# Reordered engine queues around a gated graph recurrence, with one subtraction moved from GpSimd to VectorE

**Profile.** How to read it: one execution, slowest core, us unless ns; L and a number is a source line. 1 busy time by engine, 2 the same in 40 slices (tenths; PEclk the granted TensorE clock), 3 DMA queues, 4 the chain that set the end, 5 groups by cost and what they waited for, 6 DMA issues and landing times.

```text
span 1207.3 us, 21364 instructions
## 1 busy us (share of the span) xinstructions
PE 995.2 (82%) x6252; PEld 604.0 (50%) x6252; DVE 901.5 (75%) x2390; ACT 888.8 (74%) x2001; POOL 782.6 (65%) x875
## 2 busy tenths in 40 slices
PE   3378888899889898898979898898988898999554
PEld 2244444456445464465545564465545564556343
DVE  3536588777888778886888787887889778885834
ACT  4487778886878778887879778887868778767242
POOL 3475667775786758866587757867577756745331
PEclk9689999999999999999999999999989999999767
DMA  4123242322324242322414232322414221422101
GB/s 107 48 74 81 44 131 62 80 40 58 122 51 100 36 122 60 99 52 49 135 27 114 44 104 72 92 60 50 138 27 109 41 61 53 107 53 51 55 9 35
DMA packets 204341, 86.18 MB, mean 71 GB/s; under 512 B 140625, under 2 KB 191953, under 8 KB 204241
## 3 DMA queue, kind: packets, MB, share of 16 engines
q1 hardware_dynamic: 204240, 85.10, 28.5%
HBM read 17.90 MB, written 8.39 MB: 22 GB/s over the span
## 4 chain that ended last, share of the span: by engine, by line
PE 31%; DVE 21%; ACT 20%; issue 14%; POOL 13%; DMA 1%; SPq 0%; POOLq 0%; DVEq 0%; ACTq 0%
DVE p_n L726 3%; ACT c_s L614 3%; PE p_n L955 3%; POOL ln L336 3%; ACT r_s L560 2%; POOL d_s L449 2%; DVE st L705 2%; ACT x_pre L553 2%; PE p_n L956 2%; PE p_n L959 2%; ACT res L553 2%; PE p_a L889 2%; DVE v L845 2%; DVE p_z L744 2%; PE p_a L1055 2%
## 5 line engine op out<-in xcount | busy, mean ns | idle before, releaser
L516 POOL TENSOR_TENSOR hs_st<-h_st,hs_st 128x512 f16<-128x512 f32 x128 | 150.2, 1173 | 241.4 <-ACT hs_st L610 241.3
L726 DVE SCALAR_TENSOR_TENSOR p_n<-p_n,bias_hn,r_s 128x512 f32<-128x512 f32 x160 | 121.0, 756 | 127.0 <-ACT r_s L560 117.6
L449 POOL TENSOR_TENSOR d_s<-h_st,c_s 128x512 f32<-128x512 f32 x128 | 163.8, 1279 | 50.6 <-ACT c_s L614 50.6
L955 PE MATMUL p_n<-agg_hi,v_hi 128*128 128x512 f16 x160 | 63.0, 394 | 117.5 <-DVE p_n L726 117.0
L605 ACT ACTIVATE p_z<-p_z,bias_rz,down 128x512 f32<-128x512 f32 x160 | 118.7, 742 | 20.2 <-PE p_z L959 19.7
L560 ACT ACTIVATE r_s<-p_r,bias_rz,down 128x512 f32<-128x512 f32 x160 | 123.2, 770 | 6.2 <-PE p_r L959 3.4
L614 ACT ACTIVATE c_s<-p_n,bi,down 128x512 f32<-128x512 f32 x160 | 122.9, 768 | 0.0
L553 ACT ACTIVATE res<-res,ln 128x128 f32<-128x128 f32 x256 | 105.0, 488 | 23.2 <-POOL ln L498 15.0
L734 DVE TENSOR_TENSOR agg_lo<-p_agg,agg_hi 128x512 f16<-128x512 f32 x160 | 109.0, 681 | 9.3 <-ACT agg_hi L564 9.0
L748 DVE TENSOR_TENSOR h_st<-p_z,c_s 128x512 f32<-128x512 f32 x160 | 110.6, 692 | 5.5
L610 ACT ACTIVATE hs_st<-h_st 128x512 f16<-128x512 f32 x128 | 80.3, 627 | 46.3 <-DVE h_st L748 46.2
(11 more groups left out here) (209 smaller groups left out, 3087.3 us busy)
## 6 DMA issues: line engine op xcount, KB each, us to landing
x_in<-in_x_dram SPq DMA_DIRECT2D x32, 256.0 KB, 3.9
adj_in<-in_adj_dram SPq DMA_DIRECT2D x32, 256.0 KB, 3.0
adjT_mid<-adjT_pre SPq DMA_DIRECT2D x32, 256.0 KB, 3.1
x_post<-x_pre SPq DMA_DIRECT2D x32, 256.0 KB, 2.5
adjT_post<-adjT_mid SPq DMA_DIRECT2D x32, 256.0 KB, 3.1
out_dram<-v SPq DMA_DIRECT2D x32, 256.0 KB, 2.3
n_st<-hs_st SPq DMA_TRANSPOSE x128, 3.1
res<-in_L_gnn_weight_dram SPq DMA_DIRECT2D x1, 320.0 KB, 5.2
```

What stands on the lines that cost most here:

```text
L449: pool.tensor_tensor(d_s[:, u % 2], h_old[:, u % G], c_s[:, u % 2], ALU.subtract).then_inc(d_ready, 1)
L516: pool.tensor_tensor(hs_st[:, u % G, 1], h_st[:, u % G], hs_st[:, u % G, 0], ALU.subtract)\
L726: dve.scalar_tensor_tensor(out=p_n[t % 2][:, :], in0=p_n[t % 2][:, :], scalar=bias_hn[:, 0:1], in1=r_s[:, t % 2], op0=ALU.add, op1=ALU.mul ...
L955: pe.matmul(bank[:, :], hi, xh, start=start, stop=False, skip_group_check=onto)
```

**Old kernel.**

| what | value |
|---|---|
| median of 3 runs | 1207.43 us (1205.56 to 1211.01) |
| the profiled execution | 1209.35 us, span 1207.3 us |
| busy: PE, DVE, ACT, POOL | 995.2 (82%), 901.5 (75%), 888.8 (74%), 782.6 (65%) us |
| chain that ended last | PE 31%, DVE 21%, ACT 20%, issue 14%, POOL 13% |
| ScalarE's reset gate, first and last of 160 | 69.0 and 1125.5 us, 6.64 us apart on average |
| TensorE's wait for VectorE's product (p_n) | 117.0 us |
| ScalarE's wait for the new state (h_st) | 46.2 us |

**Reference program.**

```python
def layernorm(v): ...                                    # over d, eps 1e-5, no affine
# x, adj: [128 graphs, 128, 128]
x = layernorm(x + project(expmap0(adj @ logmap0(x))))    # norms, artanh, tanh
A, h = (adj != 0), x                                     # gated recurrence, 5 layers
for l in range(5):
    agg = A^T @ (h @ weight[l])
    gi, gh = agg @ w_ih.T + b_ih, h @ w_hh.T + b_hh
    r, z = sigmoid(i_r + h_r), sigmoid(i_z + h_z)
    n = tanh(i_n + r * h_n)
    h = (1 - z) * n + z * h
x = layernorm(x + h * nodemask)
d = adj.sum(-1) - diagonal(adj)                          # normalised graph convolution
x = layernorm(x + d^-0.5 * adj * d^-0.5 @ (x @ W.T + b))
hn = layernorm(x) * gamma + beta                         # residual block
x = layernorm(x + relu(adj @ hn @ W_rel + b_rel + hn @ W_root))
```

**Patch.** GpSimd's subtraction `h - c` is now made by VectorE, right before its multiplication by the update gate. VectorE's three operations of the state update stand directly behind the product with the reset gate and ahead of the low half of the aggregate; the two groups of statistics arithmetic (LN2, LN4) stand ahead of that product. On each engine the PRE and POST stages are put into another order, and some move by a slot. The orders in a slot, in the constants' names:

The core of the diff:

```diff
@@ -42,12 +42,12 @@
 
 
 
-PRE_IN = 1
+PRE_IN = 2
 PRE_OFF = 1
-PRE_DEG = 1
+PRE_DEG = 2
 PRE_SQ = 0
-PRE_NORM_MAX = 0
-PRE_NORM = 1
+PRE_NORM_MAX = 1
+PRE_NORM = 2
 PRE_ART_SERIES = 5
 PRE_ART_LN = 6
 PRE_ART_END = 6
@@ -59,18 +59,18 @@
 PRE_BALL = 12
 PRE_BALL_END = 12
 PRE_V = 12
-PRE_V_BN = 13
-PRE_LN = 16
-PRE_LN_POW = 17
-PRE_X1 = 17
-PRE_X1_HI = 17
+PRE_V_BN = 12
+PRE_LN = 15
+PRE_LN_POW = 16
+PRE_X1 = 16
+PRE_X1_HI = 16
 PRE_X1_LO = 18
 PRE_X1T = 18
 PRE_X1T_LO = 18
 DINV_MOVE = 0
 PRE_DINV = 12
-POST_V2 = 0
-POST_V2_BN = 0
+POST_V2 = -1
+POST_V2_BN = -1
 POST_LN2 = 4
 POST_LN2_POW = 4
 POST_X2 = 5
@@ -85,9 +85,9 @@
 POST_CONV = 15
 POST_V4 = 15
 POST_V4_BN = 15
-POST_LN4 = 20
-POST_LN4_POW = 22
-POST_OUT = 24
+POST_LN4 = 19
+POST_LN4_POW = 24
+POST_OUT = 25
 
 ART_STEPS = 18
 BALL_STEPS = 2
...
@@ -443,25 +443,6 @@
             pool.wait_ge(s_const, 7)
 
             def slot(b, t):
-                for m, u in earlier(b, t, 1):
-                    h_old = h_first if u < G else h_st
-                    ge(pool, cand_ready, S * m + u + 1)
-                    pool.tensor_tensor(d_s[:, u % 2], h_old[:, u % G], c_s[:, u % 2], ALU.subtract).then_inc(d_ready, 1)
-                for p, g in due(b, t, PRE_LN_POW, 1):
-                    ln_pool(pool, ln1, ln1_step, LN_STEPS, p, g, ln1_pow, ln1_ready)
...
@@ -720,11 +716,26 @@
 
             def slot(b, t):
                 n = S * b + t
+                for q in due_batch(b, t, POST_LN2, -1):
+                    ln_dve(dve, st2, ln2, ln2_step, LN_STEPS, q, st2_done, x2_ready)
+                for q in due_batch(b, t, POST_LN4, -1):
+                    ln_dve(dve, st4, ln4, ln4_step, LN_STEPS, q, st4_done, out_ready, EPS / 4)
                 if live(b):
                     ge(dve, gates_ps, 4 * n + 2)
                     ge(dve, r_ready, n + 1)
                     dve.scalar_tensor_tensor(out=p_n[t % 2][:, :], in0=p_n[t % 2][:, :], scalar=bias_hn[:, 0:1],
                                              in1=r_s[:, t % 2], op0=ALU.add, op1=ALU.mult).then_inc(t_done, 1)
+                for m, u in earlier(b, t, 1):
+                    h_old = h_first if u < G else h_st
+                    ge(dve, cand_ready, S * m + u + 1)
+                    dve.tensor_tensor(d_s[:, u % 2], h_old[:, u % G], c_s[:, u % 2], ALU.subtract).then_inc(d_ready, 1)
+                    ge(dve, z_ready, S * m + u + 1)
+                    ge(dve, d_ready, S * m + u + 1)
+                    dve.tensor_tensor(p_zg[u % 2][:, :], p_zg[u % 2][:, :], d_s[:, u % 2], ALU.mult).then_inc(zd_done, 1)
+                    ge(dve, zd_done, S * m + u + 1)
+                    if u < G:
+                        ge(dve, hT_ps, G * (m - 1) + u + 1)
+                    dve.tensor_tensor(h_st[:, u % G], p_zg[u % 2][:, :], c_s[:, u % 2], ALU.add).then_inc(h_done, 1)
                 for p, g in due(b, t, PRE_BALL_MAX, 1):
                     part = slice(C * g, C * g + C)
                     ge(dve, sup_sq_done, G * p + g + 1)
@@ -734,18 +745,16 @@
                     dve.tensor_tensor(agg_lo[:, u % 2], p_agg[:, :], agg_hi[:, u % 2], ALU.subtract)\
                         .then_inc(agg_lo_ready, 1)
 
-                for q in due_batch(b, t, POST_LN2, -1):
-                    ln_dve(dve, st2, ln2, ln2_step, LN_STEPS, q, st2_done, x2_ready)
-                for q in due_batch(b, t, POST_LN4, -1):
-                    ln_dve(dve, st4, ln4, ln4_step, LN_STEPS, q, st4_done, out_ready, EPS / 4)
-                for m, u in earlier(b, t, 1):
-                    ge(dve, z_ready, S * m + u + 1)
-                    ge(dve, d_ready, S * m + u + 1)
-                    dve.tensor_tensor(p_zg[u % 2][:, :], p_zg[u % 2][:, :], d_s[:, u % 2], ALU.mult).then_inc(zd_done, 1)
-                    ge(dve, zd_done, S * m + u + 1)
-                    if u < G:
-                        ge(dve, hT_ps, G * (m - 1) + u + 1)
-                    dve.tensor_tensor(h_st[:, u % G], p_zg[u % 2][:, :], c_s[:, u % 2], ALU.add).then_inc(h_done, 1)
...
@@ -1043,29 +1052,19 @@
                     ge(pe, t_done, n + 1)
                     split3(p_n[t % 2], v_hi[:, l, 2], v_lo[:, l, 2], ah, al, False, True, onto=True)\
                         .then_inc(gates_ps, 1)
-                for p, g in due(b, t, PRE_IN, 1):
-                    ge(pe, adj_loaded[g], 16 * (p + 1))
-                    claim(b, "a")
-                    turn(p_a, lambda c: adj_in[:, g, c], C).then_inc(adjT_ps, 1)
-                    read_by(b, "a", adjT_ready, off_of(PRE_IN, g, 1), g)
...
+                for p, g in due(b, t, PRE_IN, 1):
+                    ge(pe, adj_loaded[g], 16 * (p + 1))
+                    claim(b, "a")
+                    turn(p_a, lambda c: adj_in[:, g, c], C).then_inc(adjT_ps, 1)
+                    read_by(b, "a", adjT_ready, off_of(PRE_IN, g, 1), g)
...
```

More of the change, by code:

```diff
@@ L382, in slot @@
             def slot(b, t):
[L383 to L387, removed]
+                for m, u in earlier(b, t, 1):
+                    if u < SN:
+                        split, = counts(SN * m + u + 1)
+                        ge(sp, s_set_act, SET_MASK)
+                        ge(sp, hl_ready, split)
+                        sp.dma_start_transpose(n_st[:, u % G].rearrange("p s c d -> p (s c) d"),
+                                               hs_st[:, u % G].rearrange("p s w -> p (s w)")).then_inc(n_turned[u % G], 16)
+                if t >= S - G:
+                    g = t - (S - G)
+                    if live(b):
+                        read, there = counts(G * (b - 1) + g + 1, 16 * (b + 1))
+                        ge(sp, conv_ps, read)
+                        ge(sp, adjT_mid_in[g], there)
+                        sp.dma_start(adjT_post[:, g], adjT_mid[:, g]).then_inc(adjT_post_in[g], 16)
+                if t >= S - G:
+                    g = t - (S - G)
+                    if live(b + 2):
+                        at, read = counts((b + 2) * BG + C * g, G * (b + 1) + g + 1)
+                        ge(sp, linked_ready, read)
+                        load_adj(at, g)
+                    if live(b + 1):
+                        moved, there = counts(16 * (b + 1), G * (b + 1) + g + 1)
+                        ge(sp, adjT_post_in[g], moved)
+                        ge(sp, adjT_ready, there)
+                        sp.dma_start(adjT_mid[:, g], adjT_pre[:, g]).then_inc(adjT_mid_in[g], 16)
                 if t == 5 and live(b):
@@ L401, in slot @@
                     load_x(at, g)
[L402 to L408, removed]
-                for m, u in earlier(b, t, 1):
[L410 to L426, removed]
+                for q, g in due(b, t, POST_OUT + 1, -1):
+                    at, rows = counts(q * BG + C * g, G * q + g + 1)
+                    ge(sp, out_ready, rows)
+                    dst = out[bass.ds(at, C), :, :].rearrange("c n d -> n c d")
+                    sp.dma_start(dst, v4[:, g]).then_inc(out_stored[g], 16)
             run(sp, slot)
@@ L483, in slot @@
                         .then_inc(n_first_lo, 1)
+                for p, g in due(b, t, PRE_NORM, 1):
+                    part = slice(C * g, C * g + C)
+                    ge(pool, art_max, G * p + g + 1)
+                    pool.tensor_tensor(art[:, 1, part], art[:, 0, part], half16[:, 0, part], ALU.pow).then_inc(art_norm, 1)
                 for q, g in due(b, t, POST_LN2_POW, -1):
@@ L499, in slot @@
                         .then_inc(ln2_ready, 1)
[L500 to L503, removed]
+                for p, g in due(b, t, PRE_OFF, 1):
+                    ge(pool, adj_loaded[g], 16 * (p + 1))
+                    ge(pool, degree_done, G * p + g - 1)
+                    pool.tensor_tensor(adj_off[:, g % 2], adj_in[:, g], graphs(offdiag), ALU.mult)\
+                        .then_inc(adj_off_done, 1)
+                for p, g in due(b, t, PRE_XT, 1):
+                    ge(pool, art_step, ART_STEPS * (p + 1))
+                    ge(pool, sup_ps, G * p + g - 1)
+                    pool.tensor_tensor(x_tan[:, g % 2], x_in[:, g], columns(tan_scale, g), ALU.mult)\
+                        .then_inc(x_tan_ready, 1)
+                for q, g in due(b, t, POST_LN4_POW, -1):
+                    ln_pool(pool, ln4, ln4_step, LN_STEPS, q, g, ln4_pow, ln4_ready)
                 for p, g in due(b, t, PRE_BALL_NORM, 1):
@@ L508, in slot @@
                         .then_inc(ball_norm, 1)
[L509 to L512, removed]
+                for p, g in due(b, t, PRE_LN_POW, 1):
+                    ln_pool(pool, ln1, ln1_step, LN_STEPS, p, g, ln1_pow, ln1_ready)
+                for p, g in due(b, t, PRE_X1T_LO, 1):
+                    ge(pool, hh_first_ready, G * p + g + 1)
+                    pool.tensor_tensor(hl_first[:, g], h_first[:, g], hh_first[:, g], ALU.subtract)\
+                        .then_inc(hl_first_ready, 1)
                 for m, u in earlier(b, t, 1):
@@ L517, in slot @@
                             .then_inc(hl_ready, 1)
```

(159 more changed lines are left out.)

127 lines of the change are left out of this document (9 added, 118 removed).

**Estimate beforehand.** No single engine was taken as the bound; waits between in-order queues, the largest a circle of VectorE, ScalarE and TensorE, stretched the slots. 1207 - 60 (shorter waits) + 32 (late low half) gave about 1179; predicted 1180 us, range 1142 to 1222.

**Effect.** The kernel now needs 4.3% less time.

The changed kernel takes 1155.4 us (median of 4 runs, 1154.5 to 1156.6) against 1206.5 us before (median of 4), a ratio of 0.957 (95% interval 0.954 to 0.960). The span of the profiled execution is 1154.0 us, the granted clock 0.965.

The account below looks back on a forecast made before the run.

Parts of the forecast that it names:

- 187 us of waits: Waits on ScalarE and VectorE, overlapping in time, that the change was to cut; a third reaching the end, about -60 us.
- a charge of 32 us: Aggregate's low half on VectorE, three operations (2.1 us) later, before the next reset gate: a fifth of a microsecond a slot.
- producers ahead of their readers: New orders cut ScalarE's adjacency-transpose wait (55.0 us) and VectorE's waits for the relu (46.1) and squares (39.3).
- the state's wait shrinks because GpSimd is out of it: State update no longer passes through GpSimd, shortening ScalarE's 46.2 us wait for the new state.
- the added work sits in idle time: The difference adds 110 us to VectorE, 0.69 us a slot, mostly in its idle time.
- The rival outcome: VectorE bounds crowded slots; half of the 110 us shows against a 40 us gain, 1222 us; slower given 0.22.

**Why the prediction was right, and where it was not.**

The forecast was faster, 1180 us with 1142 to 1222 around it; measured are 1155.4 us, a gain of 51 instead of 27. **The main cause** is the new order of TensorE's and ScalarE's queues: the changed kernel with these two orders as before took 1210.2 us, so the whole gain was gone, and with only two of their stages put back it took 1196.6 us.

The orders count because of a circle of in-order queues. Each slot runs from VectorE's product with the reset gate, over the state update, to ScalarE's cast of the new state, the candidate and the next reset gate, and back to the product. What blocks one of these queues ahead of its part of the circle lengthens the slot. The Trainium skill, page "PSUM — Partial Sum Buffer", section "Engine vs sequencer instructions", calls the queues of ScalarE, VectorE and GpSimd strict FIFO. The traces agree: in one slot of the kernel with the aggregate's low half ahead of the state update, TensorE had finished the candidate's matmuls at 525.69 us, but ScalarE waited for the state, began its cast at 526.97 and the candidate behind it at 527.51.

| kernel | us |
|---|---|
| before | 1206.5 |
| before, difference moved to VectorE alone | 1243.0 |
| the same, state update straight behind the product | 1209.8 |
| changed, but TensorE's and ScalarE's orders as before | 1210.2 |
| changed, but two transpose stages placed as before | 1196.6 |
| changed, but the aggregate's low half ahead of the state update | 1192.1 |
| changed, but the difference on GpSimd | 1176.4 |
| changed | 1155.4 |

The single losses (55, 41, 37 and 21 us) don't add up to the gain of 51: what one part is worth depends on the others.

The range held, but the sum behind 1180 us was right in part by luck. It let a third of 187 us of waits reach the end, a share chosen by judgement; one of these waits (46.2 us) did not shrink, one of 67.3 us that did was left out, and a charge of 32 us had the wrong sign. Without that charge the sum is 1147 us.

**Right: producers ahead of their readers.** The prediction took ScalarE's wait for the adjacency transposes (55.0 us), and waits of VectorE for the relu (46.1) and the squares (39.3), as what the new orders remove. They fell to 1.4, 20.8 and 15.9 us. With TensorE's adjacency transposes and ScalarE's copy of x3T (the transposed input of the residual block) put back, ScalarE's waits for the two were 58.2 and 59.2 us, VectorE's wait for the reset gate rose from 55.7 to 81.0, and the kernel took 1196.6 us. The loss stands in the slots of these stages: 20.4 us in the slots of the adjacency transposes and the two behind them, 19.9 us in those of x3T. So x3T, whose wait (67.3 to 20.5 us) was not in the sum at all, is worth about as much as the adjacency. One of the three named waits is not removed by the orders: with the new orders and the difference on GpSimd, VectorE's wait for the relu was still 46.6 us.

**Wrong: the state's wait shrinks because GpSimd is out of it.** The prediction said that ScalarE's 46.2 us wait for the new state would shorten. It stayed at 47.6. The trace of the kernel before already spoke against it: VectorE's product with the update gate waited only 4.9 us for GpSimd's difference. On GpSimd the difference ran beside VectorE's work; on VectorE it stands in one queue with the state update, 0.68 us more in the circle. Moved alone, it made ScalarE's wait 123.2 us and the kernel 37 us slower. With the new orders in place the same move is worth 21 us (1176.4 to 1155.4). Its sign depends on where in the queue the state update stands.

**Wrong: a late low half of the aggregate costs 32 us.** The prediction charged this for taking it three operations later. It does make TensorE wait (53.1 us), but taking that wait away costs time. Put back straight behind the product, the low half lengthens the circle; ScalarE's wait for the state goes from 47.6 to 122.6 us and the kernel takes 1192.1 us, 37 more. The mean granted clock was 0.97 there instead of 1.00, so a part of the 37 us may be TensorE's. In the old queues, lifting the state update ahead of the low half and of the statistics arithmetic gave 33 us (1243.0 to 1209.8). So this term had the wrong sign.

**Right, with a size off: the added work sits in idle time.** 110 us were predicted for VectorE; the difference took 122.4, and busy time rose by only 74.2. Its other operations on SBUF alone got 42 us shorter in sum (462.2 to 419.8 us), and those that touch PSUM stayed as they were (586.8 and 587.2 us); the last section shows such operations standing still beside GpSimd, which now has 182 us less to do. VectorE went from 120.7 to 136.9 of 147 us and from 21% to 45% of the chain that ended last. The rival outcome (VectorE the bound, 1222 us) did not come, but little room is left.

Not taken apart: why the same move of the difference gains 21 us at the end. GpSimd is 40% of the last chain with it and 2% without, and ScalarE's wait for GpSimd's small powers falls from 53.2 to 15.5 us, so part is GpSimd's own queue. By slots, 5 and 18 of each batch are together 36.3 us longer with the difference on GpSimd, and the others together 15.4 us shorter; in slot 18 ScalarE waits 12.5 us for those powers, and nothing once the difference is on VectorE. How much is that queue and how much the stalls is open.

**What to carry to other kernels.**

With interleaved in-order queues, look for the circle that comes back to its own start in the next slot, and add up only the operations on it: put those at the head of each queue, and whatever is needed later, such as the low half of the aggregate, behind them, even if someone then waits for it. Work moved to a faster engine can lose if it joins an engine already in that circle (37 us slower here) and win once the queue is reordered (21 us faster), so test the two together. A copy that waits for a matmul placed late in TensorE's queue blocks all that stands behind it on its own engine (two such stages cost 41 us here); move the matmul forward or the copy back.

**What the runs showed of the hardware.**

VectorE's operations on SBUF alone can stand still for a whole GpSimd operation. After the change, a 128x16 addition takes 1.07 us beside GpSimd's 128x512 one and ends with it, while in the kernel with the low half first the same operation took 0.18 us, although a 128x4 operation of GpSimd was under way. The timelines, VectorE and GpSimd of the changed kernel, then GpSimd and VectorE of the other:

```profile
518.40 1.16 POOL L506 TENSOR_TENSOR hs_st<-h_st,hs_st 128x512 f16<-128x512 f32 x1 [0.28 <-ACT hs_st L618]
...
518.52 1.07 DVE L848 TENSOR_TENSOR ln<-ln 128x16 f32<-128x16 f32 x1
```

```profile
532.68 1.08 POOL L495 TENSOR_TENSOR ball<-ball,half 128x4 f32<-128x4 f32 x1 [3.45 <-DVE ball L747]
...
533.50 0.18 DVE L848 TENSOR_TENSOR ln<-ln 128x16 f32<-128x16 f32 x1
```

GpSimd's operation ends at 519.56 us, VectorE's at 519.59. Over the whole changed kernel, 17 of VectorE's 128x16 operations with two tensors as inputs (TENSOR_TENSOR) began during a 128x512 operation of GpSimd: 16 of them took 0.76 to 1.14 us and ended 29 to 42 ns behind it. Of the 91 that began during a 128x4 one, none took over 0.21 us. The reciprocals of the same size, with one input, took at most 0.26 us beside either. The moved difference itself has a median of 681 ns and a maximum of 1,521 ns over its 128 operations on h_st. The Trainium skill, page "SBUF — State Buffer", section "SBUF: two separate sides", describes an exclusive lock on a shared pair of ports, held for the whole instruction, that also takes in a VectorE operation with two SBUF inputs against a GpSimd operation that reads SBUF; the rows beside GpSimd's 128x512 operations agree with it. Beside its 128x4 operations, which read SBUF too, no such wait is seen in the 91 cases, so for these small ones the measurement decides against a lock held for the whole of GpSimd's recorded time.

The two operations of the state update that take one input from PSUM did not do this: after the change the product with the update gate took 699 to 700 ns and the sum behind it 691 to 693 ns in all 160 cases.
